# An eight-core transformer block kernel: a stacked last product in the lookup FFN, a seventh addition on GpSimd, a split first lookup, and an end by token tile

## The diff under test

- The 48 rows of the hidden dimension beyond 640 hold their low part in the same tile as the high part, 64 partitions further down, against a second copy of the down weights' rows (the index list repeats them, and repeats 16 other rows against zeros that `clear_gap` writes). The product with the weights' high part then has 112 rows and stands for two.
- GpSimd adds the eighth square of sequence 0 as well (7 additions for 6), and `t_sum(0)` multiplies one tile by ones for two.
- ScalarE evicts both token tiles' q and k of a sequence; VectorE evicted the second.
- The first piece of indices comes in two transfers of half its width, with its own powers, mask and lookup for each half; 15 products of the blank tile stand ahead, which is 128 columns wide for 512.
- The last two hidden tiles of sequence 1 are multiplied for token tile 2 first and then for token tile 3 (`t_finish`); tile 3 has a bank of its own, and `result` waits for its own tile.
- Other instructions are reordered on VectorE and ScalarE (parts of the lists only are shown).

```diff
@@ -53,13 +53,15 @@
 TWO_BITS = 0x4000
 IDX_BIT = 10
 IDX_LOW = 0x3FF
+FIRST = LC // 2
 BYTE_ZEROS = float(0x00808080)
 BYTE_STEP = 72.0 * 2.0 ** 120 * 128.0 / 255.0
 
+STACK = HALF + REST
 assert 0 < REST <= HALF and GROUP == HALF
 
 
-def build(nc, x, gate_small, gu_idx, gr_idx, dn_idx, wq, wk, wv, wo, w_gu, w_pr, out):
+def build(nc, x, gate_small, first_idx, gu_idx, gr_idx, dn_idx, wq, wk, wv, wo, w_gu, w_pr, out):
 
     x_tok = x.rearrange("b l d -> (b l) d").rearrange("(t p) d -> p t d", p=P)
...
@@ -196,6 +198,7 @@
         O_BANK = (6, 5)
         T_BANK = ((2, 0), (3, 1))
         SUM_BANK = (7, 4)
+        LAST_BANK = 0
 
         LOOKUPS = [("G", c, f) for c in range(GCH + 1) for f in range(KT)] + [("D", c, 0) for c in range(NF // 2)]
         NL = len(LOOKUPS)
...
@@ -277,11 +282,14 @@
             def load_x(b):
                 sy.dma_start(xr[:, tiles(b), :], x_tok[:, tiles(b), :]).then_inc(x_in[b], 16)
 
+            def load_first(a):
+                sy.dma_start(idx[0][:, a * LC:(a + 1) * LC], first_idx[a]).then_inc(idx_in[0] if a else idx_a, 16)
+
             def load_idx(l):
                 kind, c, f = LOOKUPS[l]
...
@@ -410,6 +419,7 @@
             t_sum_up(4, 0)
             t_sum_up(5, 0)
             t_sum_up(6, 0)
+            t_sum_up(7, 0)
...
@@ -472,8 +482,15 @@
                     act.wait_ge(f_lo[b], m - FR + 1)
                 s.activation(f_sh[b][m % FR][0:r, :], bank[F_BANK[b][m % 2]][0:r, 0:SEQ], ACT.Silu)._wait_ge(f_z[b], m + 1).then_inc(f_s[b], 1)
 
+            def clear_gap():
+                act.wait_ge(blk, 1)
+                src = blank[HALF // 2:HALF, 0:P]
+                s.activation(fh_hi[HALF // 2:HALF, FULL, :].rearrange("p (j c) -> p j c", c=P), src[:, None, :].to_broadcast([HALF // 2, CH // P, P]), ACT.Copy).then_inc(gap, 1)
+
             def f_high(m, b):
                 r = f_rows(m)
+                if m == FULL and b == 0:
+                    act.wait_ge(gap, 1)
                 s.activation(fh_hi[0:r, m, seq(b)], f_sh[b][m % FR][0:r, :], ACT.Copy)._wait_ge(f_h[b], m + 1).then_inc(f_hi[b], 1)
 
             def ternary_abs(q):
...
@@ -497,6 +514,10 @@
             def qk_even(b):
                 t = ST * b
                 s.activation(qk[b][:, 0, :], bank[QK_BANK[t]][:], ACT.Copy)._wait_ge(qk_z, t + 1).then_inc(qk_e, 1)
+
+            def qk_odd(b):
+                t = ST * b + 1
+                s.activation(qk[b][:, 1, :], bank[QK_BANK[t]][:], ACT.Copy)._wait_ge(qk_z, t + 1).then_inc(qk_o, 1)
 
             def s_exp(b, e):
                 if e == 0:
...
@@ -793,10 +817,22 @@
                     ins._wait_ge(mk_ok, l - PR + 1)
                 ins.then_inc(pw_ok, 1)
 
+            def first_powers(a, h):
+                if h == 0:
+                    dve.wait_ge(idx_in[0] if a else idx_a, 16)
+                src = idx[0][:, a * LC:(a + 1) * LC].rearrange("p (j w) -> p j w", w=FIRST)
+                v.tensor_scalar(i16(power[0][:, 2 * h:2 * h + 2, a * FIRST:(a + 1) * FIRST]), src, IDX_BIT - 8 * h, IDX_LOW,
+                                ALU.logical_shift_left, ALU.bitwise_or).then_inc(pw_ok if a else pw_a, 1)
+
+            def first_masks(a):
+                if a == 0:
+                    dve.wait_ge(step_in, 1)
+                col = slice(a * FIRST, (a + 1) * FIRST)
+                v.tensor_scalar(mask[0][:, :, col], power[0][:, :, col], step[:], BYTE_ZEROS, ALU.mult,
+                                ALU.add)._wait_ge(pw_ok if a else pw_a, 2).then_inc(mk_ok if a else mk_a, 1)
+
             def masks(l):
                 w = lookup_width(l)
-                if l == 0:
-                    dve.wait_ge(step_in, 1)
                 if l >= MR:
                     dve.wait_ge(mk_used, GROUPS * (l - MR + 1))
                 v.tensor_scalar(mask[l % MR][:, :, 0:w], power[l % PR][:, :, 0:w], step[:], BYTE_ZEROS, ALU.mult,
...
@@ -835,7 +871,8 @@
 
             def f_low(m, b):
                 r = f_rows(m)
-                v.tensor_tensor(fh_lo[0:r, m, seq(b)], f_sh[b][m % FR][0:r, :], f32(fh_hi[0:r, m, seq(b)]),
+                dst = fh_lo[:, m, seq(b)] if m < FULL else fh_hi[HALF:STACK, m, seq(b)]
+                v.tensor_tensor(dst, f_sh[b][m % FR][0:r, :], f32(fh_hi[0:r, m, seq(b)]),
                                 ALU.subtract)._wait_ge(f_hi[b], m + 1).then_inc(f_lo[b], 1)
 
             def ternary_clamp(q):
...
@@ -870,10 +907,6 @@
                 i = q % 2
                 v.tensor_tensor(q_c[i][:], q_a[i][:], q_b[i][:], ALU.add)._wait_ge(q_sub, q + 1).then_inc(q_add, 1)
 
-            def qk_odd(b):
-                t = ST * b + 1
-                v.tensor_copy(qk[b][:, 1, :], bank[QK_BANK[t]][:])._wait_ge(qk_z, t + 1).then_inc(qk_o, 1)
-
             def s_max(b):
                 v.tensor_reduce(sc_nm[:, b, :], halves(bank[S_BANK[b]]), axis=AX.X, op=ALU.max, negate=True)._wait_ge(s_z, b + 1).then_inc(s_nm, 1)
 
...
@@ -900,49 +933,53 @@
                 b = t // ST
                 if t % ST == 0:
                     dve.wait_ge(t_rin, b + 1)
-                v.scalar_tensor_tensor(xr[:, t, :], halves(bank[DOWN_BANK[b]])[:, t % ST, :], t_ri[:, t:t + 1],
-                                       xr[:, t, :], ALU.mult, ALU.add)._wait_ge(t_y[b], 1).then_inc(y_ok[b], 1)
+                z = bank[LAST_BANK][:, 0:D] if t == TT - 1 else halves(bank[DOWN_BANK[b]])[:, t % ST, :]
+                v.scalar_tensor_tensor(xr[:, t, :], z, t_ri[:, t:t + 1], xr[:, t, :], ALU.mult,
+                                       ALU.add)._wait_ge(t_y[b], t % ST + 1 if b else 1).then_inc(y_ok[b], 1)
 
             clear_blank()
-            byte_steps()
             groups()
             table_parts()
             gate_bias()
+            byte_steps()
             table_spread(0)
+            first_powers(0, 0)
+            first_powers(0, 1)
             table_spread(1)
+            first_masks(0)
+            softplus(0)
             table_spread(2)
-            softplus(0)
-            powers(0, 0)
             softplus(1)
-            powers(0, 1)
+            first_powers(1, 0)
             softplus(2)
-            masks(0)
+            first_powers(1, 1)
+            softplus(3)
             ln_stats(1, 0)
             ln_stats(1, 1)
             ln_mean(1, 0)
...
@@ -1109,12 +1144,12 @@
             ln_var(4, 1)
             t_low(2, 0)
             ternary_cut(5)
+            ln_shift(4, 1)
             t_mult(4, 0)
             t_mult(5, 0)
             ln_norm_even(4, 1)
-            ln_shift(4, 1)
+            ternary_sign(5)
             t_low(3, 0)
...
@@ -1144,8 +1179,8 @@
             t_low(5, 1)
             t_low(6, 1)
             t_low(7, 1)
+            t_variance(1)
             result(1)
-            t_variance(1)
             result(2)
             result(3)
 
...
@@ -1185,11 +1220,23 @@
 
                 pe.wait_ge(blk, 1)
                 for i in range(n):
-                    mm(bank[TERN_BANK][:], blank[:, 0:P], blank[:], start=True, stop=True)
+                    mm(bank[TERN_BANK][:].rearrange("p (j c) -> p j c", c=P), blank[:], blank[:, None, :].to_broadcast([P, LC // P, P]), start=True, stop=True)
+
+            def first_lookup(a, e):
+                if a + e == 0:
+                    pe.wait_ge(tab, 4 + PARTS)
+                hit = mask[0][:].bitcast(FP8).rearrange("p j (w e) -> p j w e", e=GROUPS)
+                col = slice(a * FIRST, (a + 1) * FIRST)
+                for k in range(PARTS):
+                    for j in range(4):
+                        last = mm(lookup_bank(0)[j * QUAD:(j + 1) * QUAD, col], table[:, e, k, :], hit[:, j, col, e],
+                                  start=(e, k) == (0, 0), stop=(e, k) == (GROUPS - 1, PARTS - 1))
+                        if e + k + j == 0:
+                            last._wait_ge(mk_ok if a else mk_a, 1)
+                if a:
+                    last.then_inc(mk_used, 1)
 
             def lookup(l, e):
-                if l + e == 0:
-                    pe.wait_ge(tab, 4 + PARTS)
                 w = lookup_width(l)
                 if e == 0 and l >= 2:
                     pe.wait_ge(lk_out, l - 1)
...
@@ -1232,14 +1279,13 @@
                           for n in range(2 if m < FULL else 1)], True, True, need, value).then_inc(f_z[b], 1)
 
             def f_down(m, b):
-                r = f_rows(m)
                 if m == 0:
                     pe.wait_ge(lk_out, DOWN_DONE[0] if b == 0 else NL - 1)
                 elif b == 0 and m % 2 == 0:
                     pe.wait_ge(lk_out, DOWN_DONE[m // 2])
                 z = halves(bank[DOWN_BANK[b]])
-                last = products([(z[:, t, :], [(h[0:r, m, b * SEQ + t * P:b * SEQ + (t + 1) * P], w[0:r, m, :])
-                                             for h, w in ((fh_hi, fd_hi), (fh_hi, fd_lo), (fh_lo, fd_hi))])
+                terms = ((fh_hi, fd_hi, P), (fh_hi, fd_lo, P), (fh_lo, fd_hi, P)) if m < FULL else ((fh_hi, fd_hi, STACK), (fh_hi, fd_lo, REST))
```

(174 more changed lines are left out.)

18 lines of the change are left out of this document (7 added, 11 removed).

## What the kernel has to compute

```python
x = x + recurrence(layernorm(x))       # gated linear recurrence, block-diagonal gates
x = x + lut_ffn(layernorm(x))
x = x + attention(layernorm(x))
x = x + ternary_ffn(x_norm)            # gate/up and down weights in three levels, groups of 64

def lut_ffn(x):                        # x (.., 256), lut of 16 float32
    gate = x @ lut[gate_idx].T         # gate_idx, up_idx (688, 256), values 0..15
    up = x @ lut[up_idx].T
    h = silu(gate) * up                # 688 = 5 * 128 + 48
    return h @ lut[down_idx].T         # down_idx (256, 688)

def attention(x):                      # scores between features, softmax over features
    q, k, v = x @ Wq, x @ Wk, x @ Wv
    s = softmax(q.T @ k / sqrt(8))     # (256, 256) for a sequence
    return (s @ v.T).T @ Wo

def ternary_ffn(x):                    # hidden size 1024
    gate, up = split(x @ ternary(w_gate_up).T)
    h = silu(gate) * up
    h = h * rsqrt(mean(h * h) + eps)
    return h @ ternary(w_proj).T
```

## The kernel as it stood

| | |
|---|---|
| median of 3 runs | 125.51 us (125.4 to 125.52) |
| the profiled execution's own time | 125.47 us |
| its span, slowest core | 123.6 us (cores: 122.8 to 123.6) |
| TensorE products busy | 116.0 us, 94% |
| VectorE busy | 100.0 us, 81% |
| ScalarE busy | 81.8 us, 66% |
| GpSimd busy | 27.3 us, 22% |

### Its profile

One profiled execution on the slowest core, in us unless ns is written; L12 is line 12 of the kernel. 1 busy time (PEld: TensorE's weight loads), 2 busy tenths in 40 slices (PEclk: granted clock), 3 DMA queues, 4 the chain that ended last, 5 costly groups with the idle time before them and its releaser, 6 DMA issues.

```text
span 123.6 us, 2752 instructions; the slowest of 8 cores (122.8 to 123.6 us)
## 1 busy us (share of the span) xinstructions
PE 116.0 (94%) x1009; PEld 86.3 (70%) x1009; DVE 100.0 (81%) x254; ACT 81.8 (66%) x165; POOL 27.3 (22%) x55
## 2 busy tenths in 40 slices
PE   3999998999999999999999998999789999999990
PEld 1334543554576579999984886756589999999980
DVE  3799979998499768799888997299689997885942
ACT  4103699969799546627495669732999979597800
POOL 6509700002000002001201004002200365335720
PEclk9999999999999999999999999999999999999999
DMA  0894496860000000000700502500070000000022
GB/s 19 176 298 156 66 177 115 243 176 0 8 0 0 5 0 0 0 5 0 82 6 0 90 0 20 68 0 0 0 85 0 5 0 0 0 3 5 0 85 85
DMA packets 5293, 6.11 MB, mean 49 GB/s; under 512 B 544, under 2 KB 3872, under 8 KB 5280
## 3 DMA queue, kind: packets, MB, share of 16 engines
q1 hardware_dynamic: 3648, 4.36, 12.5%
q0 software_dynamic: 1632, 1.57, 10.1%
HBM read 6.98 MB, written 0.52 MB: 61 GB/s over the span
## 4 chain that ended last, share of the span: by engine, by line
PE 79%; DVE 8%; ACT 4%; DMA 4%; issue 2%; DVEq 0%; POOLq 0%
PE bank L1162 49%; PE bank L1199 18%; PE bank L1188 5%; DMA q_b<-w_gu 4%; PE bank L1179 3%; PE bank L1252 2%; PE bank L1321 2%; DVE n_lo L783 1%; ACT fw_hi L446 1%; ACT q_a L481 1%; PE bank L1218 1%; ACT g_ta L451 1%; DVE f_sh L834 1%; DVE xr L754 1%; DVE q_a L863 1%
## 5 line engine op out<-in xcount | busy, mean ns | idle before, releaser
L1199 PE MATMUL bank<-mask,table 128*32 128x512 fp8e4 (+1 forms) x432 | 25.3, 377 | 0.0
L1199 PEld LDWEIGHTS bank<-mask,table 128*32 128x32 bf16 x432 | 10.9, 94 | 11.8 <-issue 2.1
L1162 PE MATMUL bank<-n_hi,tw 128*128 128x256 f32 x64 | 16.5, 294 | 1.2 <-DVE n_lo L783 1.2
L378 POOL TENSOR_TENSOR ln_rs<-ln_ve,minus_half 128x2 f32<-128x2 f32 x8 | 6.1, 765 | 48.0 <-DVE ln_ve L769 47.8
L1162 PE MATMUL bank<-n_lo,tw 128*128 128x256 f32 x64 | 15.8, 282 | 0.0
L1162 PEld LDWEIGHTS bank<-n_hi,tw 128*128 128x128 f32 x64 | 12.2, 190 | 2.0 <-DVE n_lo L783 1.8
L1162 PE MATMUL bank<-n_hi,fw_hi 128*128 128x256 f32 x44 | 13.3, 302 | 0.0
L383 POOL TENSOR_TENSOR t_acc<-t_acc,t_sq 128x256 f32<-128x256 f32 x12 | 9.6, 800 | 15.3 <-ACT t_sq L526 14.6
L1162 PE MATMUL bank<-n_hi,fw_lo 128*128 128x256 f32 x44 | 12.4, 282 | 0.0
L1162 PE MATMUL bank<-n_lo,fw_hi 128*128 128x256 f32 x44 | 12.4, 282 | 0.0
L1162 PEld LDWEIGHTS bank<-n_lo,tw 128*128 128x128 f32 x64 | 12.2, 191 | 0.1
(11 more groups left out here) (136 smaller groups left out, 300.4 us busy)
## 6 DMA issues: line engine op xcount, KB each, us to landing
idx<-gu_idx SPq DMA_DIRECT2D x4, 256.0 KB, 6.2
q_b<-w_gu POOLq DMA_DIRECT2D x4, 256.0 KB, 4.5
idx<-dn_idx SPq DMA_DIRECT2D x3, 256.0 KB, 4.1
xr<-L_attn_x SPq DMA_DIRECT2D x2, 256.0 KB, 6.1
q_b<-w_pr POOLq DMA_DIRECT2D x2, 256.0 KB, 4.7
out<-xr SPq DMA_DIRECT2D x4, 128.0 KB, 1.7
idx<-gr_idx SPq DMA_DIRECT2D x2, 192.0 KB, 3.4
qkw<-L_attn_Wq SPq DMA_DIRECT2D x1, 256.0 KB, 3.9
```

Source lines behind the costliest of these rows:

```text
L378: g.tensor_tensor(rs[k][:, tiles(b)], ve[k][:, tiles(b)], minus_half[:], ALU.pow)._wait_ge(ln_ve[k], b + 1).then_inc(ln_rs[k], 1)
L1162: ins = mm(place, l, r, start=first and begins, stop=last and i == len(terms) - 1, skip_group_check=True)
L1199: last = mm(lookup_bank(l)[j * QUAD:(j + 1) * QUAD, :], table[:, e, k, :], hit[:, j, 0:w, e], start=(e, k) == (0, 0), stop=(e, k) == (GROU ...
```

## Expected

TensorE was taken to bound the kernel, busy 116.0 of 123.6 us. Start 0.4 - 0.1, last down product 0.4 and end 0.4 sum to 1.1 us, 125.5 to 124.4 us, 8 times in 10 between 123.4 and 125.3 us.

## On the chip

About level: a run takes 0.48% more time than it did.

| | before | after |
|---|---|---|
| median time | 125.52 us (125.29 to 125.87, 7 runs) | 126.11 us (125.72 to 126.72, 7 runs) |
| ratio | | 1.0048, 95% interval 1.0028 to 1.0069 |
| span of the slowest core; median core | 123.6 us; 123.2 us | 124.5 us; 124.1 us |
| TensorE products busy | 116.0 us | 113.6 us |

A forecast was written before the change was run, and what follows sets the result against it.

The forecast's parts named there:

- The reordering: Moved instructions in the engines' lists, booked at zero together with moving two evictions of q and k to ScalarE.
- The last down product: Middle: 12 to 8 products over both sequences at 0.12 us, 0.5 us less, perhaps 0.1 us lost in waits.
- The seventh addition: Sum of squares: 0.5 us of products saved, but TensorE waits for GpSimd until about 107.15 us; nothing booked.
- The start: Fewer warm-up products, half-width first lookups: first lookup about 0.7 us earlier; 0.4 us gained and 0.1 us lost.
- the floor of 43 ns: First lookups: if 256-column products still took 43 ns each, splitting them would cost about 1.4 us more.
- The end: Tail: token tile 2 finishes while TensorE works on tile 3, so one 0.48 us result leaves; 0.4 us gained.
- The moved evictions of q and k: Two evictions of q and k moved to ScalarE, booked at zero.
- The strongest rival: 256-column lookups at 43 ns plus TensorE waiting for ScalarE's second q and k eviction: about 125.9 us; slower given 0.09.

## Looking back

### Why the prediction was wrong

The forecast was 1.1 us faster; the change made the kernel 0.6 us slower (ratio 1.0048, interval 1.0028 to 1.0069). **The main cause: three parts of it lose about 1.2 us together, more than the new end of the program gains.** With the stacked product, the seventh addition and one moved VectorE instruction undone, the rest of the change is faster than the kernel before (125.07 us, ratio 0.9948, which is 1.0% or 1.25 us below the whole change); the kernel before with the new end alone took 125.08 us, ratio 0.9955. So nearly all of the rest's gain is the end. The starts of TensorE's products point the same way, with 1.5 us in the profiled executions: from the lookups behind the first transposes to the last down products the median core took 105.55 us before, 107.05 with the change, and 105.55 with the three parts undone.

Step by step:

1. **The reordering was booked at zero.** It cost 0.6 us through one instruction. The shift of a layernorm was moved ahead of the multiplication that releases TensorE's next up product. The shift needs a power from GpSimd, which took 1.42 us there (0.82 us before), so VectorE stood 0.60 us, and TensorE's seventh up product came 0.6 us later. With the shift alone put back the kernel took 125.89 us against 126.11, ratio 1.0004 (0.9974 to 1.0035) against 1.0048; these intervals overlap, but the delay was gone on all eight cores. The place is only half of the cause: in two kernels that kept it, four of sixteen cores had a power of 0.82 us, and no delay. Why the power took longer stays open. A list of moved lines is not neutral: each one that waits for another engine must be read for what stands behind it.

2. **The last down product was to save 0.4 us; it lost about 0.4 us.** The prediction took 4 products of 12 away at 0.12 us each and kept 0.1 us for waits. The count was right. It left out what happens between products of different row counts. TensorE's step is 0.12 us from 128 to 128 rows, from 128 to 112 and from 48 to 48, but each change from 112 or 128 rows to 48 or back costs 0.19 us more. The old form changed twice for a sequence, the new one four times, as each token tile has one product of 112 rows and one of 48. The stretch, from the last product ahead to the second behind, grew from 1.33 to 1.49 us for a sequence, which is 0.3 of the 0.4 us for the two. With 112 rows in both products it fell to 0.72 us. The Trainium skill, TensorEngine Tiling (Array Packing), Key Properties, says that changing the tiling mode, and not just the tile, drains TensorE. The trace agrees if products of 48 rows run in another mode than those of 112 and 128 rows, which no run here shows; 0.19 us would then be the price of a change. The change of rows was to be seen beforehand in the timeline of the kernel before, as steps of 0.20 to 0.22 us at either side of the 48-row products. But even without changes most of the saving was not to be had: TensorE then waited for VectorE (0.9 us for the softmax weights where 0.4 us was, 0.4 us for a low part). Of 0.5 us gained on the kernel before behind the first of the two products, 0.1 us was left at the product with the softmax weights, and the time, 126.29 us (ratio 1.0050), did not show a gain.

3. **The seventh addition was booked as neutral; it lost 0.6 us.** The mechanism was right, a wait for GpSimd against half of the sum's products, and its size was off. TensorE waited 1.09 us on the eight cores, not 0.5, and 0.45 us of products were saved. The addition took 0.99 us instead of 0.75, and 0.25 us more passed until TensorE started; the last 0.1 us is that it began 0.15 us ahead of TensorE's arrival at the sum, not 0.25. A low-part subtraction and then a bf16 subtraction of VectorE ran beside it, and the latter took 1.21 us where 0.68 us is its time alone. With six additions the wait was gone and the stretch took 0.6 us less, by the trace; that kernel's time (125.89 to 138.34 us in four runs) was inconclusive. About 0.2 us of the 0.6 hangs on the moved shift: with the shift alone put back the addition took 0.73 us, the wait was 0.82 us, and the stretch took 7.03 us instead of 7.25 (6.68 before).

4. **The start was to give 0.3 us; it gave nothing that can be measured.** The first lookup began 1.1 us earlier (0.7 us was forecast), and half lookups cost what columns say: products of 256 columns follow each other every 27 ns, those of 512 every 54 ns, so the floor of 43 ns that the prediction feared did not appear. But an earlier first product is a gain only if TensorE's next work is ready earlier too. The first transposes wait for the layernorm of x, whose last steps stand in VectorE's list behind the second piece's mask, and that mask ended no earlier (11.26 us, before 11.03, on the slowest cores). So TensorE waited 0.3 to 0.9 us between the halves and 0.5 us or more for the next piece's mask, and the first transposes came at 11.95 us, before at 11.83. The kernel before with the new start alone took 125.53 us, ratio 0.9987 (0.9968 to 1.0006).

5. **The end was right**: 0.4 us forecast, 0.56 us measured by itself. The moved evictions of q and k were rightly booked at zero: from a sequence's q and k products to its scores TensorE's starts are 5.08 us apart (5.11 before) for sequence 0 and 5.38 us (5.38) for sequence 1, with no wait ahead of the scores.

The strongest rival, slower lookups together with a wait for q and k, gave 125.9 us, close to the measured 126.11. That is chance: neither of the two came.

### What to carry to other kernels

Count products together with the changes of row count between them: an order that keeps all products of one stretch at full rows, even by multiplying rows of zeros or terms that could be left out, was 0.19 us cheaper for each change avoided. A saving on an engine that is 94% busy is worth something only up to the next wait that another engine's list sets; follow it to that wait. And in a reordered list look for each instruction that waits for another engine, and price what was pushed behind it.

### What the runs showed of the hardware

- Products of 112 rows follow products of 128 rows at the step of 0.12 us; between 48 rows and 112 or 128 each change costs 0.19 us more.
- GpSimd's power of a 128x2 tile took 0.69 to 0.74 us in five of the eight layernorm powers of the kernel before. In the fourth layernorm of sequence 1 it took 0.82 us on all cores of the kernel before and 1.42 us on all cores after, though a VectorE comparison of two bf16 tiles (0.68 us) starts 0.16 to 0.17 us behind it in both; in the kernel with the shift put back two cores had 0.81 us and six 1.42 us. The Trainium skill, SBUF — State Buffer, "SBUF: two separate sides", describes a port pair that VectorE and GpSimd share as an exclusive lock: the first to start has it for its whole instruction, and the other waits. The difference of 0.6 us is near the comparison's 0.68 us, which agrees with a wait for a whole instruction. But the power is the first by the trace's starts in both cases, and it is the power that is longer; so by these starts the order does not decide, and what does stays open.
- Half lookups of 48 products with 256 columns took 1.55 to 1.58 us, 96 products with 512 columns 5.61 us; from start to start that is 27 and 54 ns for a product. The time goes by columns down to 256.
- From the end of GpSimd's addition to the start of TensorE's sum that waited for it 0.25 us passed, on all eight cores.
